# A two-layer graph network on one core: the running counts of the edge sort, and the constant that their scan adds to, stand in a PSUM bank instead of SBUF

**Profiler page.** One profiled execution on the slowest core, in us unless ns is written; L12 is line 12 of the kernel. 1 busy time (PEld: TensorE's weight loads), 2 busy tenths in 40 slices (PEclk: granted clock), 3 DMA queues, 4 the chain that ended last, 5 costly groups with the idle time before them and its releaser, 6 DMA issues.

```text
span 5210.8 us, 87346 instructions
## 1 busy us (share of the span) xinstructions
PE 4296.7 (82%) x20011; PEld 3002.5 (58%) x20011; DVE 4576.0 (88%) x14218; ACT 2900.6 (56%) x7574; POOL 3228.9 (62%) x3370
## 2 busy tenths in 40 slices
PE   8997767676776676656999999999999999998997
PEld 3554444344444343434577777777777777776665
DVE  5888999999999989665679999999999999997666
ACT  3775555555555555300467777777777777773221
POOL 3005777777777777777277777777777777770000
PEclk9999898989989989877999999999999999999999
DMA  6443333333333333434677777777777777773000
GB/s 204 137 137 112 103 104 104 102 104 104 103 106 102 103 105 102 132 105 119 218 211 216 215 215 215 215 216 215 216 215 216 215 216 215 215 215 86 7 17 26
DMA packets 346028, 779.01 MB, mean 149 GB/s; under 512 B 75122, under 2 KB 176519, under 8 KB 345525
## 3 DMA queue, kind: packets, MB, share of 16 engines
q0 software_dynamic: 214608, 659.52, 43.7%
q1 hardware_dynamic: 127285, 111.00, 7.0%
q10 hardware_dynamic: 3632, 2.88, 0.2%
HBM read 691.52 MB, written 81.59 MB: 148 GB/s over the span
## 4 chain that ended last, share of the span: by engine, by line
PE 48%; DVE 16%; POOL 15%; issue 12%; DMA 6%; DVEq 1%; ACT 1%; SPq 0%; POOLq 0%; ACTq 0%
POOL big L752 13%; PE pb L1729 13%; PE pb L1713 10%; PE pb L427 6%; DMA big<-xt_table,big 4%; PE pb L927 3%; PE pb L2143 3%; DVE node_a L1137 3%; POOL big L1693 3%; DVE walk_s L1059 2%; PE pb L2132 2%; DVE big L1012 1%; DMA big<-kv_table,walk_s 1%; PE pb L1704 1%; PE pb L1556 1%
## 5 line engine op out<-in xcount | busy, mean ns | idle before, releaser
L1693 POOL DMA_INDIRECT big<-kv_table,walk_s x1664 | 1580.8, 950 | 541.7 <-issue 471.7
L752 POOL DMA_INDIRECT big<-xt_table,big x1617 | 1571.3, 972 | 529.0 <-issue 484.2
L761 ACT ACTIVATE walk_s<-walk_s,big 128x128 f16<-128x128 f16 x3136 | 1078.4, 393 | 793.4 <-DVE walk_s L1059 786.8
L927 PE MATMUL pb<-big,walk_s 128*128 128x256 f32 x3234 | 1124.4, 445 | 425.1 <-DMA big<-xt_table,big 403.5
L1729 PE MATMUL pb<-big,early 128*128 128x264 f32 x3328 | 836.0, 394 | 100.4 <-issue 82.9
L927 PEld LDWEIGHTS pb<-big,walk_s 128*128 128x128 f32 x3234 | 586.2, 219 | 559.6 <-DMA big<-xt_table,big 520.1
L1137 DVE TENSOR_TENSOR node_a<-node_a,pb 128x256 f32 (+1 forms) x1617 | 664.1, 411 | 249.3 <-PE pb L927 234.6
L1713 PE MATMUL pb<-node_a,late 128*128 x3328 | 813.2, 387 | 1.2 <-issue 0.7
L1729 PEld LDWEIGHTS pb<-big,early 128*128 128x128 f32 x3328 | 597.0, 190 | 222.1 <-issue 122.8
L838 PE MATMUL pb<-walk_s 128*128 128x256 f16 x1568 | 460.7, 297 | 220.9 <-ACT walk_s L761 154.1
L1713 PEld LDWEIGHTS pb<-node_a,late 128*128 128x128 f32 x3328 | 602.5, 191 | 66.9 <-issue 1.7
(11 more groups left out here) (306 smaller groups left out, 5687.9 us busy)
## 6 DMA issues: line engine op xcount, KB each, us to landing
xt_table<-big SPq DMA_DIRECT2D x98, 512.0 KB, 3.0
big<-kv_table,walk_s POOLq DMA_INDIRECT x1664, 3.7
big<-xt_table,big POOLq DMA_INDIRECT x1617
late<-pen_table SPq DMA_DIRECT2D x832, 12.1 KB
kv_table<-big SPq DMA_DIRECT2D x49, 256.0 KB, 2.8
x_store<-big SPq DMA_DIRECT2D x49, 128.0 KB
big<-in_x POOLq DMA_DIRECT2D x48, 128.0 KB, 3.4
big<-x_store SPq DMA_DIRECT2D x6, 1024.0 KB, 10.7
```

The costliest lines, as they stand in the source:

```text
L752: e.indirect_dma_start(sum_rows[:, q % SUM_ROWS, k, :], None, xt_table, bass.IndirectOffsetOnAxis(ap=idx_all[:, i:i + 1], axis=0))\
L761: ins = e.activation(hot_v[:, t % SORT_HOTS, v, :], hot_q[:, t % SORT_HOTS, :], ACT.Copy, scale=part_c[:, t:t + 1])
L927: e.matmul(pb[:, bank, 0:D], one_hot, sum_rows[:, q % SUM_ROWS, k, :], start=True, stop=True)\
L1693: e.indirect_dma_start(rows[:, q % ROW_RING, k, 0:2 * D], None, kv_table, bass.IndirectOffsetOnAxis(ap=src_i[:, i:i + 1], axis=0))\
```

**Timings so far.**

| | us |
|---|---|
| median of 3 runs | 5212.38 (5207.71 to 5214.55) |
| the profiled execution, its own time | 5212.56 |
| its span in the profile | 5210.8 |
| POOL busy | 3228.9 |
| DVE busy | 4576.0 |
| PE busy | 4296.7 |

**Task.**

```python
# x: (6250, 256), 200000 edges (src, dst) with a type of 8 and a weight; dst comes sorted
def layer0(x, edge_index, edge_type, weight, bias):
    row, col = edge_index[0], edge_index[1]          # row = src, col = dst
    xt = jnp.einsum('ni,rio->rno', x, weight)        # 8 tables of 6250 rows of 256
    messages = xt[edge_type, col]                    # one table row per edge
    out = jax.ops.segment_sum(messages, row, num_segments=num_nodes)
    return jax.nn.relu(out + bias)
...
x = _layernorm(x + layer0(...))                      # layer 0: the change is here
x = _layernorm(x + layer1(x, edge_weight1, src, dst, ...))
```

**Modification.** The ring of sums has 3 banks (2, 3, 4) instead of 4, and bank 5 goes to the ranking. It holds a ring of three running counts (`cum_p`) and the constant (`ones_p`), 128 columns each. `scatter` uses them for blocks 5 to 12. Blocks 0 to 4 go on with the places in SBUF, because bank 5 is then still used for the transposes of `x`. Once, ahead of the items, DVE waits until ACT has read the last of these transposes and then writes ones into the bank.

```diff
-        SUM_BANKS, SUM_AT = 4, 2
+        SUM_BANKS, SUM_AT, RANK_AT = 3, 2, 5
...
+        cum_p = pb[:, RANK_AT, 0:RANK_RING * P].rearrange("p (s n) -> p s n", s=RANK_RING)
+        ones_p = pb[:, RANK_AT, RANK_RING * P:(RANK_RING + 1) * P]
+        assert (RANK_RING + 1) * P <= 512 and SUM_AT + SUM_BANKS <= RANK_AT
...
             def scatter(b, j):
                 n = tiles_of(b)
+                counts, unit = (cum, ones) if b < TABLE_RANKS else (cum_p, ones_p)
                 if j < W:
-                    run[j] = c.add(e.tensor_tensor_scan(cum[0:n, j % RANK_RING, :], ones[0:n, 0:P], seen[0:n, j, :],
+                    run[j] = c.add(e.tensor_tensor_scan(counts[0:n, j % RANK_RING, :], unit[0:n, 0:P], seen[0:n, j, :],
                                                         offs[0:n, j:j + 1], ALU.mult, ALU.add))
...
                     taken[w] = seen_free[w] = c.add(e.copy_predicated(pos_r[0:n, b % 2, :],
                                                                       seen[0:n, w, :].bitcast(I16),
-                                                                      cum[0:n, w % RANK_RING, :]))
+                                                                      counts[0:n, w % RANK_RING, :]))
...
             step = mid_vector(e)
+            e.wait_ge(s_xtc, W)
+            c(e.memset(ones_p, 1.0))
             for i in range(ITEMS):
```

**Outcome.** The kernel now needs 0.54% less time.

The changed kernel takes 5185.24 us (median of 6 runs, 5179.65 to 5188.01) against 5213.28 us of the kernel before on the same chip. The ratio is 0.9946, 95% interval 0.9936 to 0.9956: 28.0 us less. The forecast was 5182, 31 us less.

A forecast was written before the change was run, and what follows sets the result against it. The prediction took POOL's back-to-back fetches in layer 0 as the bound: 5212.56 - 31.1 us for freeing the pair, with DVE's price, ring and memset at 0, gave 5181.5, rounded to 5182 us; range 5174 to 5190.

The forecast's parts named there:

- POOL is the bound, not DVE: Layer 0: POOL's fetches L752 run without a stop, 1.2765 us a step, so every nanosecond on a fetch counts.
- The pair leaves SBUF: 31.1 us: Scan L1012 and copy L1017, blocks 5 to 12: 646.5 fetches fall from 1.002 to 0.954 us, gaining 31.1 us.
- The first rival: Scan and copy beside L752: one of the two goes on holding POOL, half the gain, 5197 us; chance 0.12.
- the longest fetch: L752 at 1629.88 us, 1880 ns: the copy holds something shared, and POOL waits until DVE pauses between L1167 and L1058.
- The second rival: Slots with scan and copy: DVE's lack of pause, not operands, holds POOL; nothing gained, 5212 us; chance 0.09.
- The price on DVE: 0: Scan and copy with operands in PSUM: no extra time, bounds -8 and 197 ns an instruction.
- The margin of DVE: Layer 0 stretches: 61.5 us idle after the gain, 157 ns for each of 392 pairs; slower above 236.
- The ring: 0: PE's sums, three banks: sum i waits for add i - 3; 22 of 1568 affected, none late for its add, cost 0.
- The worst case of the forecast: PE's sum at 714.69 us would wait 4.1 us for an add, yet be done before its own add starts.
- Memset and tail: 0 and a plain shift: DVE's memset, under 272 ns once, hides before a 6.55 us wait, cost 0; PE's tail and layer 1 start earlier alike.

The follow-up runs named there:

- the repeated profile: The changed kernel run again unaltered, on the chip of later runs: 5186.2 us against 5214.6 for the kernel before, ratio 0.9944.
- the single edits: Changed kernel with only the copy freed of two SBUF inputs, 5205.5 us, or only the scan, 5194.2, against 5218.0 for the kernel before.
- the wide product: Changed kernel plus a 256-column product ahead of each scan, blocks 5 to 12: 5261.1 us with both inputs in SBUF, 5266.2 with one in PSUM.
- The narrow product: Changed kernel plus a 128-column product behind each copy, blocks 5 to 12: 5214.9 us with both inputs in SBUF, 5211.3 with one in PSUM.
- The run with the pause: Kernel before, but DVE waits for the end of each copy of blocks 5 to 12 before its next instruction: 5290.6 us, ratio 1.0152.

**Why the prediction was right, point by point.**

**POOL is the bound, not DVE.** Right, and the basis of the rest. The gain came wholly as busy time of one line on an engine that is 62% busy, while DVE with 88% did as much work as before.

**The pair leaves SBUF: 31.1 us.** Right in mechanism and size. The fetches lost 30.9 us between first and last, 48 ns each beside the pair, as the term said. That the two numbers agree within 0.2 us is luck, for the repeated profile has 28.3 us. The stretches between the pairs were the right yardstick for what would be left: 0.954 there, 0.953 now beside the pair. The first rival (one of the two goes on holding POOL) is out: the single edits show that each of the two can hold a fetch, but with both moved the fetches beside the pair are as short as those between. Not all is gone: the changed kernel still has 19 fetches that lost 0.10 to 0.26 us, and 16 of them have no DVE instruction with two tensors in SBUF within 0.5 us before their start or during them. What holds these is not shown.

I had read the longest fetch as held by the copy. That was wrong in emphasis: the scan is the larger part, 24.9 us against 13.8. The reading rested on one fetch, in which the scan stood ahead of the copy and could not be told from it. Nor do its rows show the pause of DVE that I put between L1167 and L1058: L1167 runs from 1631.19 to 1631.46, and L1058 starts at 1631.39. What ended that hold is open, since the run that was to test it could not.

**The second rival** (DVE has no pause) is out: the wide product with an input in PSUM gave DVE 129 us more to do, and the excess was 12.0 us. The rule of the Trainium skill that stood behind it ("SBUF — State Buffer", section "Who interferes with whom") has two halves. That two inputs in SBUF contend with a GpSimd instruction that reads SBUF agrees with these runs: the fetches, which read their row numbers from SBUF, lost 0.17 us each of the 18 times above. The inference that a `tensor_tensor` does not stall descriptor generation does not carry over to these fetches as a whole: a product did hold them. Whether it held the reading of the row numbers or the making of the descriptors, no run here shows.

**The price on DVE: 0.** Right within what can be seen. The copy with its source in PSUM has 288 ns, the same in SBUF 287 in that profile; in the repeated run the medians are 286 and 276. By the start times the add follows the copy 190 ns later instead of 183: 392 x 7 ns = 3 us of DVE, far inside its idle time. The rows of the copy alone are up to 16 ns longer (288 ns against 272 in the median of blocks 5 to 12 before), but what counts for DVE is when the next one starts. The scan, which also writes to PSUM, did not get slower. The 65 ns per instruction that the Trainium skill ("VectorE: DVE Perf Modes", section "The TRN2 errata — SBUF-src ops pay a fixed extra latency per instruction") would add, by the estimate of the prediction, do not show.

**The margin of DVE** was over-stated. I took all of its idle time as room, 157 ns a pair up to the point where the gain begins to be given back. The narrow product (76 us put in, 25 lost) and the wide one with its input in PSUM (392 x 0.33 = 129 us put in; 5266.2 - 0.9944 x 5216.4 = 79 lost) both say that about 50 us of the 67.4 are room, some 130 ns a pair. The run with the pause says less still: by the medians it put 392 x 0.225 = 88 us on DVE, which had 92.6 us of idle time, and lost 72.6 us although its fetches lost 10.3 us less. In 107 of the 392 places the add behind the copy started more than 0.6 us after it, later than the wait by itself would make it. So the idle time is not all room; where the rest goes is not shown.

**The ring: 0.** Right, and with more room than I had given it. The worst case of the forecast, a sum held by 4 us, is in the profile of the changed kernel as waits up to 4.8 us, no fetch waited for it, and two banks do as well as three.

**Memset and tail: 0 and a plain shift.** The memset took its place ahead of a wait of 6.55 us that is still 6.55 us. The profiled execution lost 1.8 us ahead of the first fetch and 1.8 behind the last, which is the whole difference between 30.9 and 27.3. In the other profiles the first fetch starts between 431.2 and 435.5 us (448.6 in one), with the memset as without it (431.5 to 435.5 without), so I put it down to the spread of executions, not to the change.

**What to carry to other kernels.**

A queue that issues back to back, with a constant pause, is a bound at any busy share; then look at the mean of its instruction against its median, and at where the long ones stand. In this kernel, DVE instructions that read two tensors in SBUF were what lengthened a stream of indirect fetches; with one of the two inputs in PSUM the excess fell from 41.6 to 10.7 us, at 7 ns of DVE a pair. Where a test puts an instruction beside a stream, first see from the start times that it falls on the part that matters; otherwise no difference means nothing.

**What the runs showed of the hardware that I had not expected.**

What a fetch loses depends on when the two-input instruction starts, and not smoothly. In the kernel with the wide product, all 189 fetches in which the product started between 0.25 us before and 0.13 us after their start lost 0.06 to 0.41 us; with its second input in PSUM, 154 fetches at the same phases lost at most 0.07. Around that part most fetches lose nothing, but the longest ones lie there. Of the seven over 1.4 us in the kernel with the wide product, each had it start 0.23 to 0.26 us after the fetch and lost 0.51 to 0.54 us, more than the 0.41 of the product's own row, while 48 others at that phase took 0.95 to 0.98. In the kernel before, of 38 fetches over 1.4 us, 30 had the scan start within 0.04 us of theirs (1.44 to 1.51 us), one 0.13 us after it (1.61), and seven 0.38 to 0.40 us after it (1.86 to 1.88), where 25 others lost nothing. So the phase alone does not decide for these; what else does is open.

A wait of DVE for its own copy made the next instruction start 408 ns after the copy's start in the median, against 183 ns without the wait, though the copy's own row says 275 ns.
